# A graph network on one core: one dense group of five becomes gathered edge tiles in the first and third pass

### What does this kernel compute?

```python
h = jnp.maximum(_layernorm(x), 0.0)
# GCN:   out[d] += (h @ W)[s] * dinv[s] * w * dinv[d]; + b        (first pass, w = 1)
h = _gcn_conv(embedding, src, dst, ones_e, W1, b1, n)
h = h / jnp.maximum(nrm, 1e-12)
ev = jax.nn.sigmoid(h[src] @ We1[:H] + h[dst] @ We1[H:] + be1)
agg = segment_sum(ev[:, None] * h[src], dst)                       # second pass
na = relu(agg @ Wn1 + bn1)
ev2 = jax.nn.sigmoid(na[src] @ We2[:H] + na[dst] @ We2[H:] + be2)
agg = segment_sum(ev2[:, None] * na[src], dst)                     # third pass
g = relu(agg @ Wn1 + bn1)
out = _gcn_conv(g, src, dst, ev2, W2, b2, n)                       # fourth pass
return x + out
```

### What was edited?

One of the five dense groups, the one whose edges fill the fewest edge tiles, is chosen at run time. In the first and third pass its 84 edge tiles are gathered as well (500 tiles and 552 pairs instead of 416 and 464), and only the other four groups are dense (20 count matrices in the first pass instead of 25; 196 steps in the third instead of 245). All 25 count matrices are still built, as the second and fourth pass use them. In the first pass the first dense piece comes at slot 538 instead of 458, with the last one where it was, and 320 of 552 pairs lie in the 496 slots from slot 32 to 528, where before 176 of 464 lay in the 384 slots from 32 to 416.

```diff
+EXTRA = 84
+EXTRA_PAIRS = EXTRA + GROUP_TILES - 1
+PASS_TILES = (HALF + EXTRA, HALF, HALF + EXTRA, HALF)
+PASS_PAIRS = (HALF_PAIRS + EXTRA_PAIRS, HALF_PAIRS, HALF_PAIRS + EXTRA_PAIRS, HALF_PAIRS)
+PASS_GROUPS = (GROUPS - 1, GROUPS, GROUPS - 1, GROUPS)
+PASS_STEPS = [n * NODE_TILES for n in PASS_GROUPS]
+FIRST_TILES = PASS_GROUPS[0] * GROUP_TILES
...
-PAIRS_FROM, PAIRS_EARLY = 2 * FLUSH, 176
-DENSE_FROM = FLUSH * (SURE + 2) + 10
+PAIRS_FROM, PAIRS_EARLY = 2 * FLUSH, 320
+DENSE_FROM = FLUSH * (SURE + GROUP_TILES + 2) + 10
...
 def pairs_at(s):
-    early = SURE * FLUSH
+    early = DENSE_FROM - 10
     if s <= early:
         return max(s - PAIRS_FROM, 0) * PAIRS_EARLY // (early - PAIRS_FROM)
-    return min(PAIRS_EARLY + (s - early) * (HALF_PAIRS - PAIRS_EARLY) // (SLOTS - early - FLUSH), HALF_PAIRS)
+    return min(PAIRS_EARLY + (s - early) * (PASS_PAIRS[0] - PAIRS_EARLY) // (SLOTS - early - FLUSH), PASS_PAIRS[0])
...
+        def load_group(engine, part, g, top):
+
+            return nc.values_load_multi_w_load_instructions(
+                group_i[0:1, part, g:g + 1], engines=[engine], min_val=0, max_val=top,
+                skip_runtime_bounds_check_because="four of five groups of node tiles")[1][0]
...
             def gather_pass(k):
-                for t in range(HALF):
+                for t in range(PASS_TILES[k]):
...
             def read_tile(t):
-                act.wait_ge(flushed, 16 * (t + SURE + 1))
+                act.wait_ge(flushed, 16 * (t + GROUP_TILES + SURE + 1))
+                if t % GROUP_TILES == 0:
+                    read_tile.group = load_group(SCA, 1, t // GROUP_TILES, DENSE_TILES - GROUP_TILES + 1)
...
-            pe.wait_ge(half_ready, 1)
-            nc.tensor.matmul(ps[6][:, 0:1], ones[0:1, :], half_f[0:1, 1:2], start=True, stop=True).then_inc(low_sent, 1)
+            pe.wait_ge(extra_at_ready, 1)
+            nc.tensor.matmul(ps[6][:, 0:2], ones[0:1, :], half_f[0:1, 1:3], start=True, stop=True).then_inc(low_sent, 1)
...
+            for g in range(1, GROUPS):
+                chain(nc.vector.tensor_single_scalar(group_edge[:, g:g + 1], half_f[:, 1:2], float(BLOCK * g), ALU.add))
+                nc.vector.tensor_scalar(begins_below[:, g - 1, :], first[0][:, bass.ds(dense_first, HALF)], group_edge[:, g:g + 1], None, ALU.is_lt)
...
+            chain(nc.vector.tensor_reduce(group_from[:, 1:GROUPS], begins_below, AX.X, ALU.add))
+            chain(nc.vector.tensor_tensor(group_key, group_from[:, 1:GROUPS + 1], group_from[:, 0:GROUPS], ALU.subtract))
+            chain(nc.vector.scalar_tensor_tensor(group_key, group_key, -8.0, tile_no[:, 0:GROUPS], ALU.mult, ALU.subtract))
+            chain(nc.vector.tensor_reduce(group_got[:, 0:1], group_key, AX.X, ALU.max))
+            chain(nc.vector.tensor_scalar(group_hot[:, 0:GROUPS], group_key, group_got[:, 0:1], None, ALU.is_equal))
...
             bound_tile(0, 0)
...
+            v.wait_ge(ld_extra, 64)
+            nc.vector.tensor_scalar(extra_key, extra_dst, low_bc[0:EXTRA, 1:2], extra_no[:, 3:4], ALU.subtract, ALU.add)
+            chain(nc.vector.tensor_scalar(extra_ends_i, extra_ends_i, low_bc[0:EXTRA, 1:2], 0.0, ALU.subtract, ALU.max))
...
+            chain(nc.vector.tensor_scalar(in_extra, slot_no[0:EXTRA, 0:EXTRA_PAIRS], extra_ends[:, 0:1], None, ALU.is_ge))
+            chain(nc.vector.scalar_tensor_tensor(in_extra, slot_no[0:EXTRA, 0:EXTRA_PAIRS], extra_ends[:, 1:2], in_extra, ALU.is_lt, ALU.mult))
+            nc.vector.tensor_copy(extra_src_f, extra_src).then_inc(extra_tile_ready, 1)
...
-                for it in range(DENSE_STEPS):
+                for it in range(PASS_STEPS[k]):
```

More of the change, by code:

```diff
@@ L59 @@
 DENSE_TILES = GROUPS * GROUP_TILES
-DENSE_STEPS = GROUPS * NODE_TILES
+EXTRA = 84
[4 more added lines that the diff above has]
+PASS_STEPS = [n * NODE_TILES for n in PASS_GROUPS]
+ALL_PAIRS = -(-max(PASS_PAIRS) // UNROLL) * UNROLL
+ALL_ENTRIES = -(-max(PASS_TILES) // UNROLL) * UNROLL
+FIRST_TILES = PASS_GROUPS[0] * GROUP_TILES
 BLOCK = GROUP_TILES * PART
 CHUNK = 7
-CHUNKS = 3 * DENSE_STEPS // CHUNK
+CHUNKS = sum(PASS_STEPS[1:]) // CHUNK
 WINDOW = 8
@@ L114, in sum_slot, with pairs_before, steps_before, landed_before @@
     return piece_slot(t, PIECES_EACH - 1) + PIECE_LAG + 2
-def pairs_before(it):
-    return it * HALF_PAIRS // DENSE_STEPS
+def pairs_before(k, it):
+    return it * PASS_PAIRS[k] // PASS_STEPS[k]
+def steps_before(k):
+    return sum(PASS_STEPS[1:k])
+def landed_before(k, u):
+    return 16 * sum(-(-(n - u) // UNROLL) for n in PASS_TILES[:k])
 LN_EPS, NORM_EPS = 1e-05, 1e-12
 def gnn_kernel(nc, x, src, dst, W1, b1, We1, be1, Wn1, bn1, We2, be2, W2, b2,
-               ident_in, iota_in, last_row_in, node_no_in, pair_no_in, tile_no_in, slot_no_in, half_no_in, out):
+               ident_in, iota_in, last_row_in, node_no_in, pair_no_in, tile_no_in, slot_no_in, half_no_in, extra_no_in, out):
     fp32, bf16, f16, i32, u32, u16 = mybir.dt.float32, mybir.dt.bfloat16, mybir.dt.float16, mybir.dt.int32, mybir.dt.uint32, mybir.dt.uint16
@@ L280, in gnn_kernel @@
         dense_off, half_off = (within(spare_acc[0:HALF_PART, :], at_small + 32 + 4 * k, [HALF_EACH]) for k in range(2))
-        low_bc = within(spare_acc, at_small + 40, [1])
+        low_bc = within(spare_acc, at_small + 40, [2])
+        at_extra = at_small + 42
+        extra_dst, extra_src = (within(spare_acc[0:EXTRA, :], at_extra + PART * k, [PART], i32) for k in range(2))
+        extra_key, extra_src_f = (within(spare_acc[0:EXTRA, :], at_extra + PART * (2 + k), [PART]) for k in range(2))
+        in_extra = within(spare_acc[0:EXTRA, :], at_extra + 4 * PART, [EXTRA_PAIRS])
+        extra_ends_i = within(spare_acc[0:EXTRA, :], at_extra + 5 * PART, [2], i32)
+        extra_ends = within(spare_acc[0:EXTRA, :], at_extra + 5 * PART + 2, [2])
+        at_group = at_extra + 6 * PART
+        begins_below = within(spare_acc[0:1, :], at_group, [GROUPS - 1, HALF])
+        group_from, group_hot = (within(spare_acc[0:1, :], at_group + 4 * HALF + 8 * k, [GROUPS + 1]) for k in range(2))
+        group_edge, group_key, group_later, group_first = (within(spare_acc[0:1, :], at_group + 4 * HALF + 8 * (2 + k), [GROUPS]) for k in range(4))
+        group_pick = within(spare_acc[0:1, :], at_group + 4 * HALF + 48, [2, GROUPS])
+        group_got = within(spare_acc[0:1, :], at_group + 4 * HALF + 64, [4])
+        extra_entry = within(spare_acc[0:1, :], at_group + 4 * HALF + 72, [EXTRA])
         spare_w = weights[:, :, :].rearrange("p a b -> p (a b)")
@@ L392, in load @@
             def load(end):
-                while len(loaded) * QUAD < min(end, HALF_PAIRS):
+                while len(loaded) * QUAD < min(end, PASS_PAIRS[0]):
                     at = slice(len(loaded) * QUAD, (len(loaded) + 1) * QUAD)
@@ L424, in pair_sum @@
             slot = next(s for s in range(-1, QUAD * TURNS) if m < pairs_at(s + 1))
-            return m + sum(sum_slot(t) < slot for t in range(DENSE_TILES))
+            return m + sum(sum_slot(t) < slot for t in range(FIRST_TILES))
         def tile_sum(t):
@@ L508, in _ @@
             sp.dma_start(half_src[:, :, :], src_s[bass.ds(gathered_at, HALF), :].rearrange(by_part, q=HALF_PART)).then_inc(ld_src, 16)
+            sp.wait_ge(extra_at_ready, 1)
+            extra_at = load_half(SYN, 3, 2 * HALF - EXTRA)
+            sp.dma_start(extra_dst, dst_s[bass.ds(extra_at, EXTRA), :]).then_inc(ld_extra, 16)
+            sp.dma_start(extra_src, src_s[bass.ds(extra_at, EXTRA), :]).then_inc(ld_extra, 16)
+            with nc.allow_non_contiguous_dma("first destination of each edge tile"):
+                for late in range(2):
+                    sp.dma_start(extra_ends_i[:, late:late + 1], dst_s[bass.ds(extra_at + late, EXTRA), 0:1]).then_inc(ld_extra, 16)
             def store(k, tab, lo, n):
@@ L519, in relay_pass @@
             def relay_pass(k):
[L521 to L531, removed]
+                for t in range(PASS_TILES[k]):
+                    u = t % UNROLL
+                    if u == 0:
+                        entered = nc.values_load_multi_w_load_instructions(
+                            entry_row[0:1, t:t + UNROLL], engines=[SYN], min_val=1, max_val=max(PASS_PAIRS) + 1,
+                            skip_runtime_bounds_check_because="entries are bounded when they are made")[1]
+                    sp.wait_ge(landed[u], landed_before(k, u) + 16 * (t // UNROLL + 1))
+                    sp.sem_inc(tiles_landed[k], 1)
+                    sp.wait_ge(pairs_done[k], entered[u] & NUMBER)
+                    sp.sem_inc(slots_free, 1)
             for k in range(4):
@@ L826, in _ @@
                                       c_tiles[:, bass.ds(ring, 1), :].rearrange("p o f -> p (o f)")).then_inc(flushed, 16)
-                        if j > SURE:
-                            read_tile(j - SURE - 1)
+                        if j > SURE + GROUP_TILES:
+                            read_tile(j - SURE - GROUP_TILES - 1)
```

(39 more changed lines are left out.)

156 lines of the change are left out of this document (104 added, 52 removed).

### What does the profiler show before the change?

One profiled execution on the slowest core, in us unless ns is written; L12 is line 12 of the kernel. 1 busy time (PEld: TensorE's weight loads), 2 busy tenths in 40 slices (PEclk: granted clock), 3 DMA queues, 4 the chain that ended last, 5 costly groups with the idle time before them and its releaser, 6 DMA issues.

```text
span 3002.3 us, 63571 instructions
## 1 busy us (share of the span) xinstructions
PE 2551.4 (85%) x16470; PEld 2230.5 (74%) x16470; DVE 2110.1 (70%) x6760; ACT 1728.0 (58%) x3864; POOL 1756.9 (59%) x1812
## 2 busy tenths in 40 slices
PE   4577779988888888887899999999999977878776
PEld 2344448888886778777788888888888867777776
DVE  6788876556535677777765666766676667878777
ACT  7777666666666666676754444444444454444444
POOL 5476676556303777777702766666665047777773
PEclk9699999999999899999999999999999989999998
DMA  4355555555552344444413444444444154344433
GB/s 129 123 194 183 189 185 204 211 196 192 187 194 75 106 125 131 130 117 130 130 57 104 145 132 133 134 140 124 143 124 131 56 180 130 116 128 130 130 115 111
DMA packets 185629, 419.88 MB, mean 140 GB/s; under 512 B 36655, under 2 KB 136700, under 8 KB 175533
## 3 DMA queue, kind: packets, MB, share of 16 engines
q10 hardware_dynamic: 83703, 244.23, 23.1%
q0 software_dynamic: 61472, 140.49, 17.5%
q1 hardware_dynamic: 40118, 31.23, 3.3%
HBM read 311.35 MB, written 102.16 MB: 138 GB/s over the span
## 4 chain that ended last, share of the span: by engine, by line
PE 53%; POOL 14%; issue 10%; DMA 9%; DVE 6%; ACT 5%; ACTq 3%; SPq 1%; DVEq 0%; POOLq 0%
PE ps L1185 15%; POOL rows L633 14%; PE ps_high L1176 9%; PE ps L1115 8%; DMA rows<-table,edge_src 7%; PE ps_high L1185 7%; ACT tab_area L803 4%; PE ps_high L1132 3%; PE ps L1095 3%; PE ps_high L1127 2%; PE ps_high L1265 1%; ACTq L412 1%; PE ps L1298 1%; DVE tab_area L1599 1%; DMA acc<-counts 1%
## 5 line engine op out<-in xcount | busy, mean ns | idle before, releaser
L633 POOL DMA_INDIRECT rows<-table,edge_src x1664 | 1668.1, 1002 | 933.5 <-SPq L531 396.0
L1185 PE MATMUL ps<-tab_area,acc 128*128 128x129 f32 (+2 forms) x6370 | 1039.9, 311 | 5.4 <-DVE acc L1654 3.0
L1185 PEld LDWEIGHTS ps<-tab_area,acc 128*128 128x128 f32 x6370 | 915.9, 202 | 49.6 <-DVE acc L1654 5.8
L1176 PE MATMUL ps_high<-rows,weights 128*128 x2784 | 611.1, 333 | 218.1 <-SPq L528 93.4
L1176 PEld LDWEIGHTS ps_high<-rows,weights 128*128 128x128 f32 x2784 | 460.0, 199 | 294.5 <-DVE weights L1641 114.4
L904 ACT ACTIVATE step<-xbuf,rows 128x128 f32 x928 | 356.8, 394 | 534.6 <-PE ps_high L1176 387.3
L803 ACT ACTIVATE tab_area<-ps_high x816 | 403.3, 494 | 205.6 <-PE ps_high L1132 169.9
L1654 DVE TENSOR_TENSOR acc<-acc,ps_high 128x258 f32 (+1 forms) x938 | 332.0, 354 | 206.6 <-PE ps_high L1176 195.3
L1115 PE MATMUL ps<-acc 128*128 128x128 f32 x2450 | 338.9, 283 | 47.5 <-issue 27.7
L1115 PEld LDWEIGHTS ps<-acc 128*128 128x128 f32 x2450 | 313.4, 197 | 55.1 <-issue 48.7
L1585 DVE TENSOR_TENSOR xbuf<-xbuf,ps 128x128 f32 x489 | 139.1, 284 | 268.8 <-PE ps L1095 216.9
(11 more groups left out here) (249 smaller groups left out, 3051.1 us busy)
## 6 DMA issues: line engine op xcount, KB each, us to landing
acc<-counts ACTq DMA_DIRECT2D x105, 1120.0 KB
counts<-tab_area ACTq DMA_DIRECT2D x51, 1568.0 KB
acc<-counts ACTq DMA_DIRECT2D x25, 1568.0 KB
rows<-table,edge_src POOLq DMA_INDIRECT x1664
table<-tab_area SPq DMA_DIRECT2D x6, 903.0 KB, 4.8
table<-acc SPq DMA_DIRECT2D x7, 448.0 KB, 5.0
table<-tab_area SPq DMA_DIRECT2D x6, 455.0 KB, 4.3
table<-tab_area SPq DMA_DIRECT2D x6, 448.0 KB, 3.0
```

Of the source, the lines that this page charges most:

```text
L633: nc.gpsimd.indirect_dma_start(rows[:, t % UNROLL, 0:row_floats[k]], None, tables[k], bass.IndirectOffsetOnAxis(ap=edge_src[:, t:t + 1], a ...
L1176: nc.tensor.matmul(ps[DENSE_BANKS + m % PAIR_BANKS][:, 0:WIDTH[k]], weights[:, m % W_RING, :], rows[:, bass.ds(known["slots"][m % UNROLL], ...
L1185: ins = nc.tensor.matmul(dense_sum(k, j), gate_blocks[:, n % S_RING, j * PART:(j + 1) * PART], table[:, h, 0:WIDTH[k]], start=(h == 0 and ...
```

### What were the times without the change?

| | before |
|---|---|
| time, median of 3 | 3008.43 us |
| profiled execution: time, span | 3004.23 us, 3002.3 us |
| TensorE busy, mean granted clock | 2551.4 us (85%), 0.948 |
| VectorE busy | 2110.1 us (70%) |
| ScalarE busy | 1728.0 us (58%) |
| GpSimd busy | 1756.9 us (59%) |
| first and last gather of the first pass | 114.8 us, about 800 us |
| chain of waits that ended last | TensorE 53%, GpSimd 14%, issue 10%, DMA 9% |

### What did the forecast say?

TensorE was taken to pace the third pass, with gathers nearly equal, and TensorE, ScalarE's copy and gathers the early first pass. Third pass -60, first pass -15, setup +10 gave -65 us: 2943 us, range 2912 to 2982.

### Did it help?

New time over old: 0.9871, so faster.

| | before | after |
|---|---|---|
| time, median (4 runs each) | 3006.88 us (3001.94 to 3009.59) | 2966.38 us (2965.97 to 2971.02) |
| ratio, 95% interval | | 0.9871 (0.9854 to 0.9888) |
| span of the profiled execution | 3002.3 us | 2963.8 us |
| busy: TensorE, VectorE, ScalarE, GpSimd | 2551, 2110, 1728, 1757 us | 2476, 2154, 1700, 1907 us |
| first gather of the first pass | 114.8 us | 117.2 us |

The forecast was 2943 us, from 2912 to 2982. The kernel is 40 us faster where 65 were forecast. Products with the identity matrix, which begin up to 1.5 us sooner, are left out of these marks.

What follows compares the result with a forecast made beforehand.

Steps and rivals of the forecast that it cites:

- Third pass, forecast 60 us: Third pass: TensorE sets the pace, 728 to 660 us, 68 us less; 60 us taken because gathers need about as long.
- the term for what comes back: Third pass: 500 gathers at 1.25 to 1.35 us need 625 to 675 us, so gain 60 us, not 68.
- First pass, forecast 15 us: First pass: 80 slots move from 1.22 to 0.76 us, 37 us saved; 458 slots pay 23 us; gain 15 us.
- the term that was mis-sized: First pass, early slots: 0.58 gathers a slot make it 0.76 us; 458 slots pay up to 0.05 us more, 23 us.
- Setup, forecast 10 us lost: Before the first pass: choosing the group adds some thirty small, mostly chained instructions on busy VectorE, 10 us lost.
- The way to slower: Dearer dense gathers: third pass gains 33 us, first loses 50, setup 10, 3035 us; chance of over 0.3% slower 0.07.

### Why was the prediction right in sign and range, and its gain by more than half too high?

The change made the kernel 1.3% faster (ratio 0.9871, 0.9854 to 0.9888), 40 us where 65 were forecast. The cause is that the third pass has 314 TensorE instructions less and TensorE sets its pace: the pass fell from 757.3 to 716.9 us. With the change in the third pass alone the ratio was 0.9874, with the change in the first pass alone 1.0002. So all of the gain comes from the third pass.

**Third pass, forecast 60 us, measured 40.** The forecast took TensorE for the limit, and that held before the change: 3378 instructions at 0.216 us are 728 us, and the steps and pairs took 738 us from the first dense product to the last. The new 3064 instructions are 660 us, and took 697. Of the 68 us that TensorE needs less by its count of instructions, 41 were gained. What failed is the term for what comes back: it was put at 8 us, on the ground that 500 gathers need about as long as TensorE, and is 27 us.

The reason given for that term was wrong as well. With half of the fetches left out GpSimd had half of its work, TensorE still made 220 instructions in 50 us instead of 232, and the pass took 713 us. By the waits in the trace, what brings the time back is the chain from ScalarE's gate over VectorE's pair weight to TensorE, now with 2.8 pairs a step instead of 1.9: from 1660 to 2190 us TensorE waited 43.5 us for pair weights (26.8 us its weight loads, 16.7 us its products), where its weight loads had waited 3 us before. One link is shown by a run: before every 16th pair ScalarE stops for three reads of 16 numbers, 1.02 us each, and when they were done in fours (0.31 us each, and more time in all) the pass fell by 10 us. With VectorE's reads in fours too it fell by 3 more, and with 77 us less for VectorE to add by 5, neither clearly beyond the 5 us by which equal third passes differ. TensorE's own reads of 16 numbers, 1.10 us each, 26 in the same stretch and 21 before the change, were never shortened. So of 27 us about 10 are located, and 10 or more are not. The profile before held a hint: its views count no read of numbers as busy, and the reads were there, 1.02 us each, when TensorE hardly waited.

**First pass, forecast 15 us, measured 1, which is nothing beyond the scatter.** The forecast was 37 us saved on the 80 slots that move in front of the first dense piece, 23 us lost on the slots ahead of them and nothing behind. By the starts of the slots' products, the 80 slots took 64 us instead of 101, 38 us saved. The 462 slots ahead of them took 374 us instead of 329, 45 us lost: from the first pair on, at slot 32, a slot up to the first dense piece took 0.82 us, where the forecast had 0.76, and 0.72 before, where it had 0.71. And the 274 slots behind took 325 us instead of 335, 10 us saved that the forecast did not have; why is open. In sum 3 us at the last slot and 1 us at the end of the pass (921.3 to 920.0 us). So the term that was mis-sized is what the early slots pay for their pairs: it was put down to gathers at 1.3 us each, and without half of the fetches the first piece came only 10 us sooner.

A pair costs 0.61 us among the early slots and 0.39 us among the later ones: with 256 early pairs instead of 320 the pass got 14 us shorter. With 208 it got 18 us longer than with 320; behind the first dense piece gathers then followed each other at 1.29 us nearly without rest, so by the trace they set the pace there. What in a pair costs 0.61 us early was not tested. From 150 to 510 us TensorE's weight loads for pairs waited 44 us for the two banks that the products share, and 43 us for nothing that the profile shows (22 and 29 us before): both are candidates.

**Setup, forecast 10 us lost, measured 2 or less.** VectorE did the added work, 32.3 instead of 24.6 us busy in the first 50 us, but most of it where it had been waiting. The first gather started 2.4 us later, the first product of a pair 0.2 us sooner.

**The way to slower** asked for 1.39 us a gather in the third pass and 0.85 us a slot, with 50 us lost, in the first. A gather of the third pass took about 1.30 us, and gathers were not its limit anyway. The early slots of the first pass did come near: 0.82 us, and 45 us lost ahead of the 80 slots; those 80 and the slots behind them gave 48 us back.

**What lay beside the change.** 24 of the half's 464 pairs are empty in every pass. In the third they now stop the gathers for 27 us in mid-pass, which looks like a cause and is none: without the empty pairs that pass gained 12 us, the 10 us of their own products and little else. But in the second and fourth pass they stood behind the last gather, and leaving them out gave 20 and 24 us. The kernel with all three (no empty pairs, numbers of ScalarE and VectorE in fours, 256 early pairs) took 2879.5 us, 4.1% under the kernel before.

### What carries over to other kernels?

When one engine has set the pace and you take work from it, price what it bridged so far: small stops of its suppliers that no view counts as busy, such as reads of numbers into registers, can come out as soon as it runs short. An engine that is busy from end to end beside a starved one need not be its cause; halve its work by itself before you tune it. And look at what runs behind the last transfer of a stage: the same 24 empty pairs cost 20 and 24 us there, and 12 us, about their own instructions, in the middle of another stage.

### What did the runs show of the hardware?

- A read of 16 numbers into registers took 1.02 us on ScalarE and 1.10 us on VectorE, one of 4 took 0.31 us on ScalarE: 12 numbers more took 0.71 us, about 0.06 us a number. The Trainium skill, page "DMA: Bandwidth & Descriptors", section "Latency and other measured facts", gives a floor of about 600 ns for such a load; the trace has half of that for 4 numbers.
- Gathers of 128 rows kept 1.25 us each with rows of 520 bytes (40 or 41 in most windows of 50 us, second pass) and 1.30 us with rows of 1032 bytes (38 or 39 in most, third pass): twice the bytes cost 4%. Most gathers of the timeline in the third pass show 0.95 us busy and 0.30 us of issue ahead of it, which makes 1.25 us.
- A larger ring made the kernel slower: with 8 places for pair weights instead of 6 the third pass took 763.4 us instead of 716.9. ScalarE, which then works two pairs further ahead while the slots for landed tiles stayed 16, waited 261 us of 530 for tiles to land, instead of 51 us.
